# A graph-attention and mixture-of-experts kernel: which loads the prelude waits for, and which queues issue them in which order

## The edit

Five edits, all in the prelude.

1. The DMAs that load Wq and Wk count on a semaphore of their own, `s_wq`, and TensorE's first instruction waits for that one (32) instead of for all twelve small loads (`s_wl`, 192). VectorE and ScalarE wait for the remaining ten (160) where they waited for twelve.
2. `diag` is bf16 and is multiplied with `ones_b`, the bf16 matrix of ones, instead of f32 with `ones`. There are eight products as before.
3. SP stores the rows of chunk 6 right behind those of chunk 5, ahead of the index loads, and its wait for `dst_dram` is moved behind the index loads.
4. The first loads are split: ScalarE loads the indices of slot 0, ahead of its last three `copy_keys`, and the targets of slots 0 and 1, behind them. SP loads the indices of slots 1 to 3 and the targets of slots 2 and 3.
5. VectorE's reduction at line 792 no longer waits for the 49 key transposes (`s_kb`); SP waits for them, ahead of its target loads.

```diff
@@ sync engine
-            for c in range(ITEMS_AFTER, NCH - 1):
+            for c in range(ITEMS_AFTER, NCH):
                 store_rows(c)
             sp.wait_ge(s_ir, 16)
             sp.wait_ge(s_ec, 4)
+            _, _, group = item_reader(sp, 0)
+            for s in range(1, XSLOTS):
+                load_sources(sp, s, group, s)
+            sp.wait_ge(s_m0, 1)
+            sp.wait_ge(s_kb, NT)
             sp.wait_ge(s_d16w, 16)
-            _, _, group = item_reader(sp, 0)
-            for s in range(XSLOTS):
-                load_sources(s, group, s)
-            store_rows(NCH - 1)
-            sp.wait_ge(s_m0, 1)
-            for s in range(XSLOTS):
-                load_targets(s, group, s)
+            for s in range(PEEL, XSLOTS):
+                load_targets(sp, s, group, s)
@@ vector engine
-            v.wait_ge(s_wl, 16 * 12)
+            v.wait_ge(s_wl, 16 * 10)
...
-            v.wait_ge(s_kb, NT)
             v.tensor_reduce(nm_all[:, 0:NT], krow[:, :, :], axis=X_AXIS, op=ALU.add).then_inc(s_m0, 1)
@@ scalar engine
             for o, i in ((wqk[:, :, 0:S], Wq.rearrange("(c p) s -> p c s", p=P)),
-                         (wqk[:, :, S:2 * S], Wk.rearrange("(c p) s -> p c s", p=P)),
-                         (bqk[:, 0:S], bq.partition_broadcast(P)),
+                         (wqk[:, :, S:2 * S], Wk.rearrange("(c p) s -> p c s", p=P))):
+                a.dma_start(o, i).then_inc(s_wq, 16)
+            for o, i in ((bqk[:, 0:S], bq.partition_broadcast(P)),
...
             inverse_0(NCH - 1)
+            a.wait_ge(s_ir, 16)
+            a.wait_ge(s_ec, 4)
+            a.wait_ge(s_d16w, 16)
+            _, tiles, group = item_reader(a, 0)
+            load_sources(a, 0, group, 0)
             for c in range(NCH - 3, NCH):
                 copy_keys(c)
+            for s in range(PEEL):
+                load_targets(a, s, group, s)
@@ tensor engine
-            pe.wait_ge(s_wl, 16 * 12)
+            pe.wait_ge(s_wq, 32)
...
-                last = mm(pb[6 + k // 4][:, (k % 4) * GP:(k % 4 + 1) * GP], ones[0:GP, :], diag[0:GP, k, :], start=True, stop=True,
+                last = mm(pb[6 + k // 4][:, (k % 4) * GP:(k % 4 + 1) * GP], ones_b[0:GP, :], diag[0:GP, k, :], start=True, stop=True,
```

More of the change, by code:

```diff
@@ L149, in build @@
         xlT = arena_a[:, 5100:5100 + 512].rearrange("p (b c n) -> p b c n", b=2, c=2)
-        diag = arena_a[:, 5700:5700 + 8 * GP].rearrange("p (k q) -> p k q", k=8)
+        diag = arena_a[:, 5700:5700 + 4 * GP].bitcast(BF16).rearrange("p (k q) -> p k q", k=8)
         win2 = arena_a[:, 6600:6600 + 4 * NTX].rearrange("p (k h) -> p k h", k=2)
@@ L223, in build @@
         hidden_bank = [pb[1], pb[2], pb[5], pb[6]]
-        s_cst = sem("s_cst"); s_zero = sem("s_zero"); s_wl = sem("s_wl")
+        s_cst = sem("s_cst"); s_zero = sem("s_zero"); s_wl = sem("s_wl"); s_wq = sem("s_wq")
         s_x = [sem(f"s_x{i}") for i in range(NCH)]; s_edge = sem("s_edge")
@@ L314, in counter, with load_sources, load_targets @@
             return number
+        def load_sources(eng, s, group, a):
+            for x_ in range(2):
+                eng.dma_start(idx[:, s, x_, :], srccol[:, bass.ds(group(x_, a), 1), :].rearrange("p o g -> p (o g)"))\
+                    .then_inc(s_idx[s], 16)
+        def load_targets(eng, s, group, a):
+            for x_ in range(2):
+                eng.dma_start(dstb[HP * x_:HP * x_ + HP, s, :],
+                              dst_dram[bass.ds(group(x_, a) * GE, GE)].partition_broadcast(HP)).then_inc(s_db[s], 16)
         def expert_ends(eng, e):
@@ L355, in _ @@
             sp.wait_ge(s_ec, 4)
-            sp.wait_ge(s_d16w, 16)
-            def load_sources(s, group, a):
-                for x_ in range(2):
-                    sp.dma_start(idx[:, s, x_, :], srccol[:, bass.ds(group(x_, a), 1), :].rearrange("p o g -> p (o g)"))\
-                        .then_inc(s_idx[s], 16)
-            def load_targets(s, group, a):
-                for x_ in range(2):
-                    sp.dma_start(dstb[HP * x_:HP * x_ + HP, s, :],
-                                 dst_dram[bass.ds(group(x_, a) * GE, GE)].partition_broadcast(HP)).then_inc(s_db[s], 16)
-            _, _, group = item_reader(sp, 0)
-            for s in range(XSLOTS):
-                load_sources(s, group, s)
-            store_rows(NCH - 1)
-            sp.wait_ge(s_m0, 1)
-            for s in range(XSLOTS):
-                load_targets(s, group, s)
+            _, _, group = item_reader(sp, 0)
[3 more added lines that the diff above has]
+            sp.wait_ge(s_kb, NT)
+            sp.wait_ge(s_d16w, 16)
+            for s in range(PEEL, XSLOTS):
+                load_targets(sp, s, group, s)
             def load_x(c, b, last=False):
@@ L392, in _ @@
                     sp.sem_inc(tk_s, 1)
-                    load_targets(s, group, s + XSLOTS)
+                    load_targets(sp, s, group, s + XSLOTS)
                     sp.wait_ge(s_g[s], sp.to_reg(k * (32 * G) + 32 * G))
                     sp.sem_inc(tk_s, 1)
-                    load_sources(s, group, s + XSLOTS)
+                    load_sources(sp, s, group, s + XSLOTS)
             n_items = kept(sp, n_quads * 4 + PEEL, NG // 2, ITEMS)
@@ L1116, in _ @@
             copy_sources(1)
-            a.wait_ge(s_wl, 16 * 12)
+            a.wait_ge(s_wl, 16 * 10)
             for c in range(2, NCH):
@@ L1164, in _ @@
             number = counter(a, 0)
-            _, tiles, _ = item_reader(a, 0)
             copy_keys_of(tiles, 0)
```

## The program it belongs to

```python
def gnn(x, src, dst, Wq, bq, Wk, bk):            # N = 6250, D = 256, 25 columns
    q = tanh(x @ Wq + bq)
    k = x @ Wk + bk
    s = concatenate([src, arange(N)]); d = concatenate([dst, arange(N)])
    w = sum(q[s] * k[d], axis=1) / 5
    ew = exp(w - segment_max(w, d)[d])
    alpha = ew / segment_sum(ew, d)[d]
    return segment_sum(alpha[:, None] * x[s], d)

def ffn(x, ...):                                  # 8 experts, top 2
    xn = layernorm(x) * gamma + beta
    w_full = softmax over the top 2 of (xn @ Wr + br)
    return sum over e of w_full[e] * (gelu(xn @ W1[e] + b1[e]) @ W2[e] + b2[e])

x = x + gnn(layernorm(x), src, dst, ...)
x = x + ffn(layernorm(x), ...)
```

## Where the time went without the edit

| | |
|---|---|
| time, median of 3 runs | 1746.17 us (1745.69 to 1755.23) |
| profiled execution | 1746.6 us, its span 1745.0 us |
| PE, DVE, ACT, POOL busy | 1123.7, 744.0, 520.3, 1087.4 us |
| first gather issued | 108.45 us |
| last gather issued | 1168.8 us |
| routing stage begins | about 1185 us |
| mean granted clock of TensorE in the item loop | 0.63 |

### Profiler output for the unedited kernel

How to read it: one execution, slowest core, us unless ns; L and a number is a source line. 1 busy time by engine, 2 the same in 40 slices (tenths; PEclk the granted TensorE clock), 3 DMA queues, 4 the chain that set the end, 5 groups by cost and what they waited for, 6 DMA issues and landing times. The chain is left out here.

```text
span 1745.0 us, 29521 instructions
## 1 busy us (share of the span) xinstructions
PE 1123.7 (64%) x6627; PEld 771.4 (44%) x6628; DVE 744.0 (43%) x2949; ACT 520.3 (30%) x1461; POOL 1087.4 (62%) x1100
## 2 busy tenths in 40 slices
PE   4916556556556555555565565565451999999997
PEld 4813223323323222232232232234451888888886
DVE  6714444444444444444444444447661222222222
ACT  1523222222222223222222222221110343333333
POOL 2037777777777777777777777763775344444444
PEclk9956666566566666656656656665555999999999
DMA  8474444444454444444544444546754355454544
GB/s 174 99 180 131 128 131 128 131 129 128 127 132 128 131 128 128 131 128 130 130 127 128 131 128 131 128 102 171 223 166 136 59 96 95 96 96 73 117 76 60
DMA packets 161412, 217.75 MB, mean 125 GB/s; under 512 B 60586, under 2 KB 128624, under 8 KB 161261
## 3 DMA queue, kind: packets, MB, share of 16 engines
q0 software_dynamic: 63568, 158.86, 36.4%
q1 hardware_dynamic: 95910, 58.56, 14.2%
q10 hardware_dynamic: 1912, 0.09, 0.1%
HBM read 174.20 MB, written 42.75 MB: 124 GB/s over the span
## 5 line engine op out<-in xcount | busy, mean ns | idle before, releaser
L526 POOL DMA_INDIRECT arena_a<-rows_dram,idx x848 | 802.4, 946 | 344.5 <-issue 254.9
L1332 PE MATMUL pb<-arena_a,arena_b 128*64 128x257 f32 x1696 | 376.8, 622 | 0.7 <-ACT arena_b L1155 0.7
L1308 PE MATMUL pb<-ident,qs 128*128 128x128 f32 x212 | 70.7, 435 | 416.6 <-ACT qs L1140 416.6
L589 POOL DMA_INDIRECT out_dram<-arena_b,tokB x104 | 162.6, 1564 | 225.3 <-DVE arena_b L1030 209.4
L837 DVE SCALAR_TENSOR_TENSOR acc<-acc,alpha,pb 32x257 f32 x424 | 203.3, 480 | 112.2 <-issue 100.0
L1332 PEld LDWEIGHTS pb<-arena_a,arena_b 128*64 128x64 f32 x1696 | 179.0, 220 | 156.5 <-issue 154.4
L819 DVE CUSTOM_DVE_ANT_0 arena_b<-pb,mask,nmo 128x512 f32<-128x512 f32 x106 | 79.6, 751 | 365.4 <-PE pb L1317 356.9
L1308 PEld LDWEIGHTS pb<-ident,qs 128*128 128x128 f32 x212 | 29.8, 198 | 448.6 <-ACT qs L1140 417.7
L1425 PE MATMUL pb<-arena_b 128*128 128x256 f32 x832 | 190.6, 383 | 1.2 <-ACT arena_b L1215 1.2
L1433 PE MATMUL pb<-arena_b 128*128 128x256 f32 x832 | 188.2, 379 | 0.0
L1425 PEld LDWEIGHTS pb<-arena_b 128*128 128x128 f32 x832 | 159.9, 192 | 23.7 <-ACT arena_b L1215 1.6
(11 more groups left out here) (183 smaller groups left out, 1082.6 us busy)
## 6 DMA issues: line engine op xcount, KB each, us to landing
arena_b<-dst_dram SPq DMA_DIRECT2D x216, 64.0 KB, 2.9
arena_b<-xe_dram SPq DMA_DIRECT2D x53, 260.0 KB, 3.3
arena_a<-rows_dram,idx POOLq DMA_INDIRECT x848
arena_b<-in_L_ffn_W_dram POOLq DMA_DIRECT2D x16, 512.0 KB, 6.5
rows_dram<-acc SPq DMA_DIRECT2D x14, 493.5 KB, 5.6
acc<-in_x_dram SPq DMA_DIRECT2D x13, 448.0 KB, 13.9
arena_a<-in_x_dram SPq DMA_DIRECT2D x13, 448.0 KB, 6.5
out_dram<-arena_a SPq DMA_DIRECT2D x13, 448.0 KB, 7.0
```

Of the source, the lines that this page charges most:

```text
L526: g.indirect_dma_start(out=xg[:, (s * 2 + x_) * G + j, :], out_offset=None, in_=rows_dram[:, :], in_offset=bass.IndirectOffsetOnAxis(ap=id ...
L589: g.indirect_dma_start(out=out[:, :], in_=ybuf[:, k, :], in_offset=None, out_offset=bass.IndirectOffsetOnAxis(ap=tokB[:, k:k + 1], axis=0) ...
L1308: last = nc.tensor.transpose(pb[0][:, x_ * P:(x_ + 1) * P], qs[:, x_, :, :].rearrange("p j s -> p (j s)"), ident[:, :])
L1332: last = mm(sums_bank[b][HP * x_:HP * x_ + HP, 0:W1COLS], probT[:, b, j * P + HP * x_:j * P + HP * x_ + HP], xg[:, (s * 2 + x_) * G + j, 0 ...
```

## On the chip

Change in run time: -0.92%.

| | before | changed |
|---|---|---|
| time, median | 1747.65 us (7 runs, 1745.54 to 1757.14) | 1731.01 us (7 runs, 1726.18 to 1738.38) |
| ratio | | 0.9908, 95% interval 0.9884 to 0.9931 |
| profiled execution | span 1745.0 us | span 1729.4 us |
| first transpose | 22.53 | 12.90 |
| last products | 87.84 | 79.48 |

The changed kernel is faster by 0.92%, or 16.6 us, where 18.7 were forecast. The forecast of 1727.5 was 3.5 too low; 1.5 of that is the time before, which was 1746.17 in three runs and is 1747.65 in seven. 1731.01 lies inside the range of 1724 to 1737, and 0.5 above the narrower span of 1725.5 to 1730.5 that the forecast gave itself.

A forecast was written before the change was run, and what follows sets the result against it. GpSimd's gathers were taken to bound the loop, so the prelude is worth what it moves the first gather. Terms 10.0, 0.5 and 8.4 sum to 18.9, giving 1727.5 us off the median of 1746.17; range 1724 to 1737.

The forecast's parts named there:

- rival E: No change within a few us, because the item loop takes back the head start by 1.6% longer gathers; chance 0.02.
- The start (10.0): Prelude: TensorE's first transpose at 12.3 instead of 22.53, waiting only for Wq and Wk; 10.0 us of it survives.
- rival B: One of two moves does nothing: Wq or Wk lands late, or stores wait longer; 1732 to 1737 us, chance 0.08.
- The counts (+0.5, VectorE sets the pace): Prelude: bf16 count products take 0.85 instead of 3.71 us, but VectorE, late next, gains only 0.5 us from it.
- Parts 1 and 2 together (10.5): Earlier first transpose and bf16 counts bring TensorE's last products 10.5 us earlier, the clock still rising by chunk 4.
- 1 us more or less: Assumed for TensorE's chunks: a low clock spell like the one at 69.1 costs 1 us more or less.
- The stores (8.4): End of prelude: chunk 6's rows issued ahead of index loads bring the first gather 8.4 us earlier, between 7.5 and 10.3.
- The split (0): End of prelude: slot 0's indices, loaded by ScalarE, land by 97, before the stores at 99; nothing on the path.
- the moved waits (0): VectorE's reduction comes some us earlier, SP waits for the keys instead; targets and x loads come later, at nothing.
- A: TensorE's clock stays low in the prelude, 1736.3 us, or rises only before chunk 5, 1731; chance 0.27 for both.
- C: More than forecast: the clock rises in the first chunks and the store doesn't queue; 1724 us, chance 0.06.
- D: Slower: ScalarE, with six DMA issues and new waits, becomes the bound; about 1757 us at 43 us late; chance 0.02.

The follow-up runs named there:

- the start alone: Kernel before with only TensorE's first wait changed to Wq and Wk; counts stay f32, stores and loads keep their order; 1737.82 us, ratio 0.9933.
- the wait filled: Changed kernel plus 28 unread bf16 products in TensorE's wait ahead of chunk 5; median 1730.83 us, ratio 0.9922.
- the spread stores: Changed kernel with f32 counts, item list written and read by GpSimd's queue, chunk 5's tanh ahead of chunk 6's biases, ScalarE's exponentials earlier; 1730.5 us, ratio 0.9921.
- the combination: Changed kernel plus 28 unread products ahead of chunk 5, item list through GpSimd's queue and chunk 5's tanh ahead of chunk 6's biases; 1730.71 us, ratio 0.9903.
- the early work alone: Changed kernel plus 66 unread bf16 products, 36 before TensorE's first transpose and 30 in chunk 1; median 1731.91 us, ratio 0.9925.
- the best version: Changed kernel with 66 early unread products, 28 more ahead of chunk 5, and the last stores spread further; 1724.99 us, ratio 0.9879.

## Afterwards

### Why the prediction was right, and where it was off

**The frame held.** The change was right in kind and size: both moves bring the first gather forward, and the loop keeps the lead. Over the 14 profiles of this study the first gather lies between 85.2 and 110.2 us, and the span less the first gather between 1633.5 and 1639.3. The loop takes nothing back (rival E), and the prelude is worth what it moves the first gather, within 3 us either way.

**The start (10.0).** The first transpose was forecast at 12.3 and came at 12.90; Wq and Wk had landed, as the wait was for VectorE. (That rules out the first half of rival B.) But the third statistics end at 31.38, 8.5 earlier than 39.91 and not 10.0, because VectorE waited 1.29 for the rows of chunk 1, a load for which the prediction named no wait:

```profile
15.99 2.38 DVE L626 BATCH_NORM_STATS2 st<-acc 128x6 f32<-128x256 f32 x7 [1.29 <-DMA acc<-in_x_dram]
...
30.80 0.58 DVE L629 BATCH_NORM_AGGREGATE mv<-st 128x2 f32<-128x6 f32 x7
```

**The counts (+0.5, VectorE sets the pace).** 0.90 us against the forecast 0.85, so TensorE gained 2.8 there and stood 8.5 + 2.8 = 11.3 earlier at chunks 3 and 4; by chunk 5 VectorE had stopped it, with the wait of 1.55. The prediction said that VectorE is late next; it did not say what an idle TensorE then costs. Alone the edit gives a ratio of 1.0011 (0.9986 to 1.0035), that is nothing.

**Parts 1 and 2 together (10.5).** This is the term that was mis-sized: 8.4. The start gave 8.5 instead of 10.0, and the counts 2.8 on top of it. Up to the start of chunk 5 the lead was still 11.5, since the kernel before had paid for its own low stretch by then: its chunk 4 took 8.89 us, against 7.03 in the kernel of the start alone, which had none. What failed is the price of a low stretch, taken as the same "1 us more or less": it was 10.2 instead of 6.8 us long and came behind TensorE's wait for VectorE. Chunk 5 took 10.24 us (7.58 in the start alone), and 11.5 earlier became 8.4 at the last products. With the wait filled it was 10.3 in one profile and 9.6 in the other.

**The stores (8.4).** 7.8, within 7.5 to 10.3. The issue of chunk 6's rows begins 0.03 behind the last tanh (within 0.2 was forecast). The queueing was rightly expected: the six stores are issued up to 86.63, 4.0 us behind the last tanh, and the DMA share at 88 to 90 is 1.00 at 283 GB/s. The Trainium skill, "DMA: Bandwidth & Descriptors", Rules for kernel authors, says that more queues save issue time only, since they share the engines. The runs fit that, with no gain shown for the split and a difference of at most 1.8 us, but none was made to test it; the two index loads cost ScalarE 2.73.

**The split (0), the moved waits (0).** The split is worth between 0 and 1.8, and not clear of 0: with SP's index loads behind the stores they are the last to come in two kernels, and in one profile of the changed kernel ScalarE's are. No run takes the moved waits alone. ScalarE's copy of gathered rows was forecast at 102 to 106 and came at 110.42, covered all the same: it follows the first gather by 18.1 us (17.1 before), where the prediction allowed 10 and about 2.

**The sum** was 18.9 and the profiles differ by 15.6: 8.4 at the last tanh and 7.8 in the gap move the first gather by 16.1; the gathers take 1.0 longer, and what stands behind them 0.5 less.

**The rivals.** A had 0.27 as something that the kernel does or doesn't. It is something that each execution does or doesn't: one profile of two shows it. 7 of 13 runs of the changed kernel are above 1735, though only three of them have the high mean clock that goes with it. The first seven runs had three above 1735 and gave 1731.01; the next six, on the same kernel, four, and gave 1736.51. So how near the measured median came to 1727.5 is in part luck, and 0.27 was low for a single execution. That 1731 is also A's figure for a late rise is chance, as the profiled execution rose at 47. B and C are not what the profile shows: TensorE had its weights in time, the clock did not rise in the first chunks, and the stores queued. D did not come about with ten more loads on ScalarE. A small slip in the chances: two thirds of 0.55 and the 0.06 of C are 0.43, not 0.45.

**Left open.** What decides, at 47, whether the clock rises: TensorE's rows up to there are alike in both executions. What makes it fall: the wait of 1.55 has a fall behind it in four profiles of four, but the kernel before, the spread stores, the combination and the early work alone fall without it. Whether bf16 counts make the rise rarer: of the kernels with the early start and the moved stores, f32 ones have 3 of 12 runs above 1735, bf16 ones without added products 15 of 27, but they ran on different occasions.

### What to carry to other kernels

When one engine runs without a gap behind a prelude, cost a prelude edit by what it moves that engine's first instruction, and look at the two things that come last there. Saving time on an engine that is then early for its next input can save nothing, if its clock falls behind the wait (2.8 us saved at the counts, last products 1.9 later, ratio 1.0011). Work that nobody needs, put into such waits, was in the best version, together with the stores spread further (ratio 0.9879, the edit alone 0.9908); how much of the step is the filler's is not separated. And where the runs of one kernel fall in two groups, one profile is one draw: profile until both are seen, ahead of explaining differences of a few microseconds.

### What the hardware did that was not expected

- The same program, alike to 0.5 us up to 47 us, ran four chunks at 2.4 GHz (with one low stretch) in one execution and at 1.2 GHz in another; the spans differ by 9.7 us.
- The granted clock's column reads 1.00 from the start to the first fall (64 us in one profile, beyond 120 in another), also while rows show the 1.2 GHz level: to 47 us in the one, through all seven chunks in the other. Durations of a repeated instruction (four transposes: 1.06 to 1.09, or 0.60) tell the level.
- A wait of 1.55 us of TensorE had a low stretch of 10.2 us behind it in the changed kernel. With the wait filled to 0.36 there was one of 3.4 us; in a second kernel with the same filler (0.35) none until 75.5, and from there a low clock to the last products.
- The issue of chunk 6's two row stores ended 4.0 us behind the last tanh when four others stood just before them, against 1.33 us for the same two alone.
